# Layer 3 of a four-layer graph network: the partial sums are laid out feature-first, and each reduction is put one iteration later

**Trace summary.** The page is one execution under the profiler, slowest core; times in us unless marked ns, Lnnn a source line. Parts: engine busy times, 40 slices in busy tenths (PEclk is TensorE's granted clock), DMA queues, the critical chain, the costliest instruction groups (busy, mean ns, idle before and its releaser), DMA issues. The chain is left out here.

```text
span 15229.1 us, 159494 instructions
## 1 busy us (share of the span) xinstructions
PE 10281.3 (68%) x59370; PEld 6340.3 (42%) x59370; DVE 11071.1 (73%) x16354; ACT 2681.0 (18%) x3352; POOL 10651.3 (70%) x10775
## 2 busy tenths in 40 slices
PE   0156662899999550000009997999799979988997
PEld 0155552455555220000005555555555555545554
DVE  2799995788888313333338996999699969987997
ACT  0122221011011000000002222222122212222222
POOL 3777665667676677777776775777577757766775
PEclk9999999999999555555559998999899989998998
DMA  5122222111111122222212221222122212221221
GB/s 199 44 63 63 61 68 44 42 45 45 41 46 40 62 85 75 72 72 72 72 56 65 75 76 57 74 79 75 54 75 78 80 53 76 75 75 58 77 75 62
DMA packets 677475, 1029.60 MB, mean 68 GB/s; under 512 B 252382, under 2 KB 526347, under 8 KB 652027
## 3 DMA queue, kind: packets, MB, share of 16 engines
q1 hardware_dynamic: 311483, 763.42, 14.1%
q0 software_dynamic: 344384, 236.12, 7.5%
q10 hardware_dynamic: 21216, 25.94, 0.5%
HBM read 587.57 MB, written 479.53 MB: 70 GB/s over the span
## 5 line engine op out<-in xcount | busy, mean ns | idle before, releaser
L1785 POOL DMA_INDIRECT l3g<-TQ,srcs x5040 | 4810.2, 954 | 1768.3 <-issue 1533.4
L1873 PE MATMUL ps<-qs,oh 128*128 128x384 bf16 (+1 forms) x33600 | 5742.4, 330 | 364.1 <-DVE l3g L2042 322.2
L1873 PEld LDWEIGHTS ps<-qs,oh 128*128 128x128 bf16 x33600 | 3245.9, 98 | 2798.8 <-DVE l3g L2042 525.9
L2042 DVE TENSOR_REDUCE l3g<-pt 128x32 f32<-128x416 f32 x2800 | 2427.0, 867 | 96.1
L1187 PE MATMUL ps<-qs,l1oh 128*128 128x396 bf16 (+1 forms) x12096 | 2287.6, 356 | 179.9 <-DVE l1oh L1286 137.4
L969 POOL DMA_INDIRECT l0g<-T,srcs x1568 | 1645.2, 1049 | 845.6 <-issue 492.6
L1090 POOL DMA_INDIRECT T<-p,poss x1568 | 1535.7, 979 | 725.4 <-issue 479.2
L1695 POOL DMA_INDIRECT l2g<-Y,t x1568 | 1680.3, 1072 | 489.5 <-issue 489.5
L2037 DVE TENSOR_TENSOR pt<-ps,l3m 128x416 f32<-128x416 f32 x2800 | 1626.2, 581 | 396.8 <-PE ps L1873 395.8
L1187 PEld LDWEIGHTS ps<-qs,l1oh 128*128 128x128 bf16 x12096 | 1226.6, 102 | 1240.6 <-issue 110.3
L1949 ACT COPY l3o<-l3of 128x1792 f32<-128x1792 f32 x280 | 972.4, 3473 | 3322.4 <-DVE l3of L2073 3322.4
(11 more groups left out here) (394 smaller groups left out, 10978.4 us busy)
## 6 DMA issues: line engine op xcount, KB each, us to landing
W<-l3o SPq DMA_DIRECT2D x140, 1792.0 KB, 5.8
kb<-KG SPq DMA_DIRECT2D x280, 320.0 KB, 3.2
l3g<-TQ,srcs POOLq DMA_INDIRECT x5040
l3t<-AT SPq DMA_DIRECT2D x140, 448.0 KB, 3.9
bLB<-KT SPq DMA_DIRECT2D x112, 448.0 KB
Y<-yb SPq DMA_DIRECT2D x49, 1024.0 KB, 3.9
l1kb<-KG SPq DMA_DIRECT2D x112, 288.0 KB, 3.4
W<-l1o SPq DMA_DIRECT2D x28, 952.0 KB, 3.7
```

Of the source, the lines that this page charges most:

```text
L1785: e.indirect_dma_start(G3[s][:, j, :], None, TQ, bass.IndirectOffsetOnAxis(ap=srcs[:, c * C + j:c * C + j + 1], axis=0)).then_inc(z3[f"g{s ...
L1873: x_ = e.matmul(ps[k % 3][:, 0:32 * n], OH[k // SB][:, g, 128 * (k % SB):128 * (k % SB) + 128], QS[:, p, 32 * n0:32 * (n0 + n)], start=g = ...
L2042: e.tensor_reduce(G3[r // KP % 3][:, C - KP + r % KP, :], PT[r % 3][:, :, :].rearrange("p h f -> p f h"), AXX, ALU.add).then_inc(z3["red"], 1)
```

**Timings so far.**

- time, median of 3 runs: 15232.25 us (15230.89 to 15234.02)
- the profiled execution: 15230.89 us, its span 15229.1 us
- PE: 10281.3 us busy, 68%
- DVE: 11071.1 us busy, 73%
- POOL: 10651.3 us busy, 70%
- layer 1's picks: from 2635.5 to 4998 us
- layer 3: 140 chunks in five rounds, from about 8040 us on

**Computes.**

```python
# layer 1: attention on cosine similarity
norm_h = feat / norm
cos = jnp.sum(norm_h[src] * norm_h[dst], axis=-1)
...
out = jax.ops.segment_sum(feat[src] * p[:, None], dst, num_segments=N)

# layer 3: five rounds over the same edges
for l in range(L):
    xt = x.reshape(n, T, FT)
    xi = xt[dst]
    xj = xt[src]
    h = jnp.concatenate([xi, xj, ee_b], axis=-1)
    h = jnp.einsum('etk,tkf->etf', h, pW) + pb
    ssum = jax.ops.segment_sum(h, dst, num_segments=n)
    mx = jax.ops.segment_max(h, dst, num_segments=n)
    ...
```

**Modification.** In layer 3 the node parts `QS`, the bank and the buffer `PT` are laid out as (feature, h), as layer 1 has them. The bank is written with 13 words to a feature; the last three groups write 12 of 13. `parts` now goes through `by_group` and `in_parts`, two pieces for each copy or subtraction. In both layers `together` is called one iteration later: after `by_h(r)` comes `together(r - 1)`, and the last one of a chunk follows the chunk's loop. No wait's count is changed.

```diff
--- before.py
+++ after.py
@@ -337,7 +337,7 @@
             KB = [sb(ph, f"kb{i}", [128, SB * 128], F16) for i in range(2)]
             OH = [sb(ph, f"oh{i}", [128, PG, SB * 128], BF16) for i in range(2)]
             M5 = [sb(ph, f"l3m5{i}", [128, KP, PH], BF16) for i in range(2)]
-            PT = [sb(ph, f"pt{i}", [128, PH, 32]) for i in range(3)]
+            PT = [sb(ph, f"pt{i}", [128, 32, PH]) for i in range(3)]
             F3 = Fix(ph, "f3", OF[0][:, :, :].rearrange("p a b -> p (a b)"))
 
 
@@ -1422,7 +1422,8 @@
                         if c >= 2:
                             e.wait_ge(z1["prod"], c - 1)
                     by_h(r)
-                    together(r)
+                    if k:
+                        together(r - 1)
                     one_hots(r // SB1 + 1, SPREAD1[k % SB1])
                     if 1 <= k < 21:
                         next(steps, None)
@@ -1432,6 +1433,7 @@
                         next(cell, None)
                     if k == 34 and c + 1 < NCH:
                         which(c + 1)
+                together(KP1 * c + KP1 - 1)
             run(chunk(NCH - 1))
             e.wait_ge(z1["lastT"], 2)
             a = vc.up(e.tensor_copy(fe[:, 0, :], ps[7][0:33, 0:128]).then_inc(vec, 1))
@@ -1870,8 +1872,9 @@
                 for g in range(PG):
                     for p in range(3):
                         n0, n = GROUPS[g]
-                        x_ = e.matmul(ps[k % 3][:, 0:32 * n], OH[k // SB][:, g, 128 * (k % SB):128 * (k % SB) + 128],
-                                      QS[:, p, 32 * n0:32 * (n0 + n)],
+                        x_ = e.matmul(ps[k % 3][:, 0:32 * PH].rearrange("p (f h) -> p f h", h=PH)[:, :, 0:n],
+                                      OH[k // SB][:, g, 128 * (k % SB):128 * (k % SB) + 128],
+                                      QS[:, p, 32 * n0:32 * (n0 + n)].rearrange("p (f h) -> p f h", h=n),
                                       start=g == 0 and p == 0, stop=g == PG - 1 and p == 2)
                 x_.then_inc(z3["pk"], 1)
 
@@ -2007,13 +2010,15 @@
                 if l:
                     e.wait_ge(*z3.at("pk", KP * l * NCH))
                 for p in range(3):
-                    rows = (QN if p == 0 else QR[p - 1])[:, 0:NC, :].rearrange("p a b -> p (a b)")
-                    i_ = e.tensor_copy(QS[:, p, :], rows)
+                    rows = QN if p == 0 else QR[p - 1]
+                    for to, of in zip(in_parts(QS[:, p, :], 32), by_group(rows, 32)):
+                        i_ = e.tensor_copy(to, of)
+                        if p < 2:
+                            vc.up(i_.then_inc(vec, 1))
                     if p < 2:
-                        a = vc.up(i_.then_inc(vec, 1))
-                        e.wait_ge(vec, a)
-                        a = vc.up(e.tensor_tensor(QR[p].rearrange("p a b -> p (a b)"), rows, QS[:, p, :],
-                                                  ALU.subtract).then_inc(vec, 1))
+                        e.wait_ge(vec, vc.n)
+                        for to, of, less in zip(by_group(QR[p], 32), by_group(rows, 32), in_parts(QS[:, p, :], 32)):
+                            a = vc.up(e.tensor_tensor(to, of, less, ALU.subtract).then_inc(vec, 1))
                         e.wait_ge(vec, a)
                 i_.then_inc(z3["parts"], 1)
 
@@ -2030,17 +2035,17 @@
                     x_.then_inc(z3["oh"], 1)
 
             def bank(r):
-                return ps[r % KP % 3][:, 0:32 * PH].rearrange("p (h f) -> p h f", h=PH)
+                return ps[r % KP % 3][:, 0:32 * PH].rearrange("p (f h) -> p f h", h=PH)
 
             def by_h(r):
                 e.wait_ge(*z3.at("pk", r + 1))
-                e.tensor_tensor(PT[r % 3][:, :, :], bank(r), M5[r // KP % 2][:, r % KP, :, None].to_broadcast(
-                    [128, PH, 32]), ALU.mult).then_inc(z3["ev"], 1)
+                e.tensor_tensor(PT[r % 3][:, :, :], bank(r), M5[r // KP % 2][:, r % KP, None, :].to_broadcast(
+                    [128, 32, PH]), ALU.mult).then_inc(z3["ev"], 1)
 
             def together(r):
                 e.wait_ge(*z3.at("ev", r + 1))
-                e.tensor_reduce(G3[r // KP % 3][:, C - KP + r % KP, :], PT[r % 3][:, :, :].rearrange("p h f -> p f h"),
-                                AXX, ALU.add).then_inc(z3["red"], 1)
+                e.tensor_reduce(G3[r // KP % 3][:, C - KP + r % KP, :], PT[r % 3][:, :, :], AXX,
+                                ALU.add).then_inc(z3["red"], 1)
 
             def add(i, d):
                 if d == 0:
@@ -2110,6 +2116,7 @@
                             scan(i - 1, (k - 6) // 4, (k - 6) // 2 % 2)
                         if k == 16 and i + 1 < ALL3:
                             which(i + 1)
+                    together(KP * i + KP - 1)
                 i = (l + 1) * NCH - 1
                 for d in range(2):
                     add(i, d)
```

**After the run.** The edit cost 2.4% of the run time.

The changed kernel takes 15599.08 us (15594.99 to 15605.77, 4 runs) against 15233.14 (15230.89 to 15239.55, 4 runs) of the kernel before: a ratio of 1.024, 95% interval 1.0222 to 1.0257. It is 366 us slower; 523 were forecast, 15,755, inside the range of 15,440 to 15,990. The profiled execution took 15589.4 us, its span 15587.6, so 358.5 more than the profiled one of before.

A forecast was written before the change was run, and what follows sets the result against it. Layer 3's chunk was taken as PE's 43.0 us of work plus 3.4 us of waits, ended by DVE's reduction. 15231 + 378 (layer 3) + 100 (layer 1) + 45 (parts) = 15,754, given as 15,755; range 15,440 to 15,990.

The forecast's parts named there:

- Rival A: Both layers lose nothing by the new order: 15,136 us, or 15,122 without stride cost; chance 0.07.
- rival B: Gaps in layer 3's PSUM output cost the matmuls nothing: 15,509 us; chance 0.08.
- rival C: All strided matmuls in layer 3 take the larger extra cost, 384-column form 356 ns: 15,992 us; chance 0.10.
- D: About no change: free PSUM gaps and PE's waits half as long as walked, 15,236 us; chance 0.03.
- Bank written feature-first: Layer 3's nine gapped matmuls a pick slow from 326 to about 343 ns; a pick takes 2.12 us, not 2.00.
- short kind: Of layer 1's two strided matmul records, 350 and 364 ns, the shorter; taken for layer 3 at 13 ns extra each.
- The walk's delay: Time from the end of a pick's matmul stream on PE to `by_h` on DVE, taken as 0.4 us.
- old walk: PE's and DVE's lists stepped against each other in today's order: 3.45 us of waits, 46.45 us a layer 3 chunk.
- layer 3's term: Layer 3 in sum: 49.15 us a chunk against 46.45, +2.7 us x 140 chunks = +378 us.
- Chunk boundary: In layer 3 a chunk's first pick waits for `together(18)`, now behind `by_h(19)`: 1.1 us a chunk.
- Layer 1: The order alone there adds waits, mainly behind `fill`: +3.7 us x 27 chunks = +100 us, bounds 0 and +160.
- Parts: PE waits for `parts`, which grow from 6.5 us a round to 16.1 or 15.6: +45 us.

The follow-up runs named there:

- e1: The kernel before with only the new order of `together` in both layers, layer 3's layout left as it was: 15642.58 us, ratio 1.0268.
- e2: The changed kernel with `together(r)` right behind `by_h(r)` again in both layers, so the layout alone: 15103.63 us, ratio 0.9914.
- e3: The changed kernel; in layer 3 a pick waits for `by_h` three picks before, not its reduction, and `by_h` gains a guarding wait: 15228.07 us, ratio 0.9995.
- e4: The changed kernel, but in layer 3 the reduction of pick 18 stands ahead of `by_h(19)` again: 15448.61 us, ratio 1.0140.
- e5: The changed kernel with 14 words to a feature instead of 13 in layer 3's PSUM bank: 15434.49 us, ratio 1.0131.
- e6: The changed kernel with one unused element behind the first group of each part of layer 1's table, making all sources even: 15543.28 us, ratio 1.0205.
- e7: The layout alone (`together` in its old place), with 14 words to a feature in both layers' banks and even sources in layer 1: 14937.89 us, ratio 0.9806.
- e8: The changed kernel, but in layer 1 `together` of pick 23 stands ahead of `fill`: 15545.48 us, ratio 1.0208.

**Why the prediction was right, and where it missed.**

**Direction and mechanism.** The order costs because `together` queues behind a `by_h` that waits for a later pick, and this was right. e1 has the cost without the layout, and e2 has the layout without the cost. e3 takes the cost away in layer 3 by changing only what a pick waits for, and e4 takes away the part at the chunk's start. What the prediction did not price is the layout alone, and it pays under either order. With the old order the shorter reduction ends all of PE's waits, 3.4 us a chunk; with the new one it takes them from 5.8 us (e1: 48.8 less 43.0 of work) to 2.9 (48.1 less 45.2). Both are more than the 2.2 us that the slower matmuls cost. The order costs 408 us without the layout and 495 with it. Rival A (the order harmless) is refuted by e1 and by e2, rival B (the gaps free) by the 343 ns after and by e5, rival C (all of the long kind, 356 ns) by the same 343, and D falls with B.

**Bank written feature-first.** Forecast 343 ns and 2.12 us a pick; the trace has 343 ns and starts 2.11 us apart. The choice of the short kind was right, and for the reason given: e6 turns layer 1's long ones into short ones by moving the sources to even elements. The step's size was 13 ns a matmul, 12.9 measured (means of 175.4 against 162.5 ns from start to start of the 384-column form). The Trainium skill ("PSUM — Partial Sum Buffer", Specifications: 8-byte cachelines, and any non-contiguous pattern slows matmuls significantly) agrees with e5 in its first half: pairs of words are what is paid. Its second half does not hold here as stated: at a pitch of 14 the 384-column form has gaps and takes 327 ns, as it did contiguously.

**The walk's delay, the step that missed.** The prediction took 0.4 us from the end of a pick's stream to `by_h`, from the earlier trace rows. It read the two matmuls of the earlier trace rows as the pick's last two. They are not; this row of the same kernel, a fifth of a microsecond later, shows the last one:

```profile
4046.43 0.36 PE L1187 MATMUL ps<-qs,l1oh 128*128 128x396 bf16 x1
```

It starts at 4046.43 and streams 0.19, so the stream ends at 4046.62 and `by_h` starts at 4046.83: 0.21 us, the same as at 9109.75 and 9109.96 after the change. The delay was taken twice as long as it is. It went unseen because the old walk met the trace's 46.4 us partly by luck. Its 3.45 us of waits for the reduction (3.26 with 0.21, as only the first of them shrinks) stand against 2.96 in the trace (1.42, 0.60 and 0.46, each with 0.16 hidden). The difference is ACT's wait ahead of a mix, which the walk left out: 0.32 shown, 0.48 with the hidden part.

With 0.21, the new walk has waits of 0.2, 0.9 and 0.9 us inside the chunk and 0.9 at its start, about 3.0 instead of 3.7: with PE's 45.2 us of work (a pick takes 2.11 us, not 2.12) 48.2 us a chunk, where the trace has 48.1. The old side is 46.4, ACT's wait included. So layer 3's term is +1.6 us a chunk, x 140 = 224, where +2.7 and 378 stood. That is 154 of the 165 us between the forecast of +523 and the profiled +358.5.

**Chunk boundary.** Forecast 1.1 us, shown 0.75 of idle time and 0.16 hidden under a record; e4 takes 1.05 us off a chunk.

**Layer 1.** Forecast +3.7 us a chunk and +100, measured +3.6 and +97. That the sum was right is partly luck. A chunk without a dip of the clock takes 85.5 us, so the order alone costs 2.8 us, not 3.7: the wait behind `fill` was forecast as 3.0 and is 2.66 + 0.17, and the other waits come to less as well. The missing 0.8 us a chunk, some 25 us in sum (15 dips of about 1.7 us), are a loss that the prediction had not priced, the clock's dips (below). It had named such a dip as what would make things slower, on the ground that waits of up to 1.6 us left the clock at 1.00.

**Parts.** +45 forecast, +36 measured: the casts and subtractions with a step of 32 words took 2.09 us for 1152 elements, where the forecast went by layer 1's 2.26 and 2.35 for 1188.

**Still open.** e3 says that without the reduction in PE's wait the new order loses nothing in layer 3; the same wait in layer 1 wasn't tried. Nor does any run tell why only about half (15 of 28) of the equal waits in layer 1 bring a dip of the clock.

**What to carry to other kernels.**

Moving an instruction one iteration later in an engine's list puts it behind every wait that the next iteration begins with. Before doing so, look who counts it: if the producer's release hangs on it, the producer loses a whole step of run-ahead, and a 2 us burst of other work that was covered turns into a wait; release the buffer by the instruction that last reads it. And a layout that helps the reader must be priced at the writer: here the matmuls' output runs in PSUM cost by pairs of words, and an even start and an even length kept the writer's pace (e5: 163 ns, as contiguous, where the odd pitch took 176).

**What the runs showed of the hardware.**

**A wait of 2.66 us can lower the clock.** Windows in layer 1 of the changed kernel, ahead of the wait behind `fill`, just after it, and the next two (us, PE, PEld, DVE, ACT, POOL busy with counts, granted clock, DMA):

```profile
3505.00:3509.00 4.00, 4.00 (x23) 2.17 (x22) 3.21 (x8) 0.00 (x0) 3.09 (x4) 1.00 0.10 14
3514.40:3515.60 1.20, 1.20 (x7) 0.69 (x8) 1.20 (x3) 0.00 (x0) 1.12 (x1) 1.00 0.10 14
3515.70:3519.00 3.30, 3.30 (x11) 1.42 (x10) 1.31 (x5) 0.00 (x0) 2.50 (x3) 0.50 0.43 104
3519.20:3523.00 3.80, 3.80 (x22) 2.05 (x21) 2.02 (x6) 0.00 (x0) 2.89 (x4) 1.00 0.11 13
```

PE waits for 2.66 us up to 3514.40; 1.3 us after it resumes, the granted clock is 0.50, the lower level of 1.2 GHz, for 3.4 us, and eleven matmuls run in 3.3 us where the next 3.8 us hold 22. It happens in 15 of 28 chunks, though the wait stands in all of them; in seven of the 15 the clock falls already 0.4 to 0.5 us before PE resumes. It happens in none of the kernel before, whose longest such wait is 1.38 us, nor in e7 with waits of up to 1.75, nor inside layer 3's chunks. With the wait down to 1.85 us (e8) only one dip is left, the one behind 1.95. The loss is about 1.7 us a dip.

**Odd source addresses.** A bf16 moving operand (the table part that streams through the array) that starts at an odd element costs its matmul about 12 ns more when the output has gaps. In layer 1 of the kernel before, the 396-column form takes 194 ns from start to start from an odd element and 182.5 from an even one, and with all of them even (e6) 181. The contiguous ones of 429 columns show no such step.
